# A Mamba and mixture-of-experts kernel: low parts in three operations, another order of low parts and products, and last products that begin on the high part

## The diff under test

GpSimd makes the low part of a weight block in three operations of 128 columns. In the loop it makes one due hidden low part before the weights' low parts and not after. VectorE, where two blocks are due in one step, alternates: a low part, a weighting, a low part, a weighting. The last block's hidden low part is made by VectorE alone. The last four down products wait only for the high part before their first two matmuls, and for the low part before their third. Ahead of the loop, ScalarE makes the second sequence's high parts before it keeps `x2`, and TensorE runs half step 11 before the second logits.

```diff
+ENDING = 4
...
-                pool.tensor_tensor(w_lo[:, at], staged(i), w_hi[:, at].bitcast(F32), ALU.subtract).then_inc(wlo_ready, 1)
+                for k in range(3):
+                    one = slice(k * P, k * P + P)
+                    ins = pool.tensor_tensor(w_lo[:, at][:, one], staged(i)[:, one], w_hi[:, at].bitcast(F32)[:, one], ALU.subtract)
+                ins.then_inc(wlo_ready, 1)
...
             for e in STEPS:
+                lows = [p for p in due(e, LOW) if p < NC - 1]
+                for p in lows[0:1]:
+                    hidden_low(p)
                 for i in splits_at(e):
                     low_part(i)
-                for p in due(e, LOW):
+                for p in lows[1:]:
                     hidden_low(p)
...
                 if i == 9:
+                    experts_high(1)
                     keep_x2(1)
-                    experts_high(1)
...
-                tt(h_lo[q % NH][:, HS:TB], h_t[q % NT][:, HS:TB], h_hi[q % NH][:, HS:TB].bitcast(F32), ALU.subtract).then_inc(lov_ready, 1)
+                own = slice(HS if q < NC - 1 else 0, TB)
+                tt(h_lo[q % NH][:, own], h_t[q % NT][:, own], h_hi[q % NH][:, own].bitcast(F32), ALU.subtract).then_inc(lov_ready, 1)
...
-                for p in due(e, LOW):
-                    hidden_low(p)
-                for p in due(e, 0):
...
+                lows, fresh = due(e, LOW), due(e, 0)
+                for k in range(max(len(lows), len(fresh))):
+                    for p in lows[k:k + 1]:
+                        hidden_low(p)
+                    for p in fresh[k:k + 1]:
+                        weighted(p)
...
-            half_step(10)
+            half_steps(10, SPLIT)
             logits_of(1)
-            half_step(11)
...
-                    pe.wait_ge(lop_ready, p + 1)
-                    pe.wait_ge(lov_ready, p + 1)
-                    three(down_ps[:, :], w_of(2, p), h_hi[p % NH][:, :], h_lo[p % NH][:, :], p == 0, p == NC - 1).then_inc(down_done, 1)
+                    wk, hi, lo = w_of(2, p), h_hi[p % NH][:, :], h_lo[p % NH][:, :]
+                    if p >= NC - ENDING:
+                        pe.wait_ge(hhi_ready, p + 1)
+                    else:
+                        pe.wait_ge(lop_ready, p + 1)
+                        pe.wait_ge(lov_ready, p + 1)
+                    pe.matmul(down_ps[:, :], wk[0], hi, start=p == 0, stop=False)
+                    pe.matmul(down_ps[:, :], wk[1], hi, start=False, stop=False)
+                    if p >= NC - ENDING:
+                        pe.wait_ge(lov_ready, p + 1)
+                        if p < NC - 1:
+                            pe.wait_ge(lop_ready, p + 1)
+                    pe.matmul(down_ps[:, :], wk[0], lo, start=False, stop=p == NC - 1).then_inc(down_done, 1)
```

More of the change, by code:

```diff
@@ L894, in hidden_low, with weighted @@
                     dve.wait_ge(down_done, q - NH + 1)
-                tt(h_lo[q % NH][:, HS:TB], h_t[q % NT][:, HS:TB], h_hi[q % NH][:, HS:TB].bitcast(F32), ALU.subtract).then_inc(lov_ready, 1)
+                own = slice(HS if q < NC - 1 else 0, TB)
+                tt(h_lo[q % NH][:, own], h_t[q % NT][:, own], h_hi[q % NH][:, own].bitcast(F32), ALU.subtract).then_inc(lov_ready, 1)
+            def weighted(p):
+                if p < SPLIT:
+                    dve.wait_ge(half_a, SPLIT + p + 1)
+                else:
+                    dve.wait_ge(a_ready, p - SPLIT + 1)
+                if p >= NT:
+                    dve.wait_ge(lop_ready, p - NT + 1)
+                    dve.wait_ge(lov_ready, p - NT + 1)
+                if p < SC:
+                    dve.tensor_copy(h_t[p % NT], a_t[p % NA]).then_inc(h_ready, 1)
+                else:
+                    dve.wait_ge(rwT_ready, 1)
+                    tt(h_t[p % NT], a_t[p % NA], rw_ps[:, :], ALU.mult).then_inc(h_ready, 1)
             for e in STEPS:
```

## What the kernel has to compute

```python
def _mlp(x, gw, uw, dw):
    return jax.nn.silu(x @ gw.T) * (x @ uw.T) @ dw.T
...
rw = _route(x, gate_w, gate_bias)
expert_out = jax.vmap(lambda gw_, uw_, dw_: _mlp(x, gw_, uw_, dw_))(Wg, Wu, Wd)
routed = jnp.einsum('eth,te->th', expert_out, rw)
shared = _mlp(x, Sg, Su, Sd)
out = (routed + shared).reshape(B, S, H)
```

## Where the time went without the edit

| what | value |
|---|---|
| median of 3 runs | 142.57 us (141.93 to 142.61) |
| the profiled execution, its time | 142.68 us |
| its span on the slowest core | 140.9 us (139.1 to 140.9 over the cores) |
| mean granted TensorE clock, both dies | 0.997 and 0.998 |
| TensorE matmul busy | 133.5 us (95%) |
| VectorE busy | 118.1 us (84%) |
| ScalarE busy | 96.4 us (68%) |
| GpSimd busy | 95.9 us (68%) |
| weight low parts on GpSimd (L369) | 46, mean 1042 ns |
| hidden low parts on GpSimd (L431) | 46, mean 693 ns |
| hidden low parts on VectorE (L895) | 46, mean 637 ns |

### One profiled run, no edit

How to read it: one execution, slowest core, us unless ns; L and a number is a source line. 1 busy time by engine, 2 the same in 40 slices (tenths; PEclk the granted TensorE clock), 3 DMA queues, 4 the chain that set the end, 5 groups by cost and what they waited for, 6 DMA issues and landing times.

```text
span 140.9 us, 2592 instructions; the slowest of 8 cores (139.1 to 140.9 us)
## 1 busy us (share of the span) xinstructions
PE 133.5 (95%) x715; PEld 109.8 (78%) x715; DVE 118.1 (84%) x275; ACT 96.4 (68%) x201; POOL 95.9 (68%) x139
## 2 busy tenths in 40 slices
PE   5989999999999899899999999999999999999990
PEld 4656777888998799588878888888888888888850
DVE  2673699779668359969999999999999999999962
ACT  0449894286576965577988885977797689766520
POOL 4449465747696870087669999879878978784340
PEclk9999999999999999999999999999999999999999
DMA  4876703400743430006105425233213000000002
GB/s 86 172 224 157 308 15 110 110 3 19 194 126 112 125 103 0 0 10 189 27 0 137 117 88 149 74 112 111 62 58 112 0 0 0 0 2 5 2 2 74
DMA packets 5633, 11.26 MB, mean 80 GB/s; under 512 B 882, under 2 KB 2418, under 8 KB 5618
## 3 DMA queue, kind: packets, MB, share of 16 engines
q1 hardware_dynamic: 4768, 10.04, 25.5%
q10 hardware_dynamic: 850, 1.05, 2.5%
HBM read 10.82 MB, written 0.26 MB: 79 GB/s over the span
## 4 chain that ended last, share of the span: by engine, by line
PE 72%; DVE 13%; issue 4%; POOL 4%; ACT 3%; POOLq 1%; DVEq 0%; ACTq 0%
PE bank L966 17%; PE bank L968 16%; PE bank L967 16%; PE bank L931 4%; PE bank L977 4%; PE bank L978 4%; DVE arena L748 3%; POOL arena L421 2%; DVE arena L916 2%; PE bank L1071 2%; DVE arena L853 1%; POOL h_lo L431 1%; PE bank L1062 1%; PE bank L1007 1%; ACT L556 1%
## 5 line engine op out<-in xcount | busy, mean ns | idle before, releaser
L369 POOL TENSOR_TENSOR w_lo<-w_stage,w_hi 128x384 fp32r<-128x384 f32 x46 | 47.4, 1042 | 23.5 <-ACT w_hi L463 22.5
L966 PE MATMUL bank<-x_hi,w_hi 128*128 128x512 f32 (+1 forms) x116 | 41.3, 356 | 0.7 <-DVE arena L748 0.7
L968 PE MATMUL bank<-x_lo,w_hi 128*128 128x512 f32 (+1 forms) x116 | 40.1, 345 | 0.0
L967 PE MATMUL bank<-x_hi,w_lo 128*128 128x512 f32 (+1 forms) x116 | 40.0, 345 | 0.0
L599 ACT ACTIVATE h_hi<-arena 128x512 fp32r<-128x512 f32 x46 | 28.6, 633 | 13.7 <-DVE arena L916 11.0
L431 POOL TENSOR_TENSOR h_lo<-arena,h_hi 128x208 fp32r<-128x208 f32 x46 | 31.4, 693 | 7.3 <-ACT h_hi L599 7.1
L916 DVE TENSOR_TENSOR arena<-arena,bank 128x512 f32<-128x512 f32 x44 | 28.7, 675 | 0.0
L895 DVE TENSOR_TENSOR h_lo<-arena,h_hi 128x304 fp32r<-128x304 f32 x46 | 28.2, 637 | 0.3 <-ACT h_hi L599 0.3
L966 PEld LDWEIGHTS bank<-x_hi,w_hi 128*128 128x128 f32 x116 | 21.9, 189 | 4.7 <-issue 1.6
L853 DVE TENSOR_TENSOR arena<-bank,arena 128x512 f32<-128x512 f32 x34 | 23.1, 679 | 1.4 <-PE bank L968 1.4
L968 PEld LDWEIGHTS bank<-x_lo,w_hi 128*128 128x128 f32 x116 | 21.9, 189 | 2.7
(11 more groups left out here) (149 smaller groups left out, 163.8 us busy)
## 6 DMA issues: line engine op xcount, KB each, us to landing
w_stage<-in_wall SPq DMA_DIRECT2D x23, 384.0 KB, 3.8
arena<-in_wc SPq DMA_DIRECT2D x2, 192.0 KB, 6.6
arena<-in_wc ACTq DMA_DIRECT2D x1, 384.0 KB, 8.2
arena<-in_wc ACTq DMA_DIRECT2D x1, 256.0 KB, 7.2
arena<-in_x SPq DMA_DIRECT2D x1, 128.0 KB, 3.3
arena<-in_x ACTq DMA_DIRECT2D x1, 128.0 KB, 3.6
arena<-in_wc ACTq DMA_DIRECT2D x1, 128.0 KB, 6.0
arena<-in_mo SPq DMA_DIRECT2D x2, 64.0 KB, 6.0
```

The lines of the kernel that those rows point to most:

```text
L369: pool.tensor_tensor(w_lo[:, at], staged(i), w_hi[:, at].bitcast(F32), ALU.subtract).then_inc(wlo_ready, 1)
L966: pe.matmul(o, wk[0], hi, start=first, stop=False)
L967: pe.matmul(o, wk[1], hi, start=False, stop=False)
L968: return pe.matmul(o, wk[0], lo, start=False, stop=final)
```

## Measured

The edit cost 0.88% of the run time.

The changed kernel takes 143.71 us, the median of four runs (143.46, 143.67, 143.75 and 146.20 us); the kernel before takes 142.44 us. Runs with one disturbed die, such as the one of 146.20 us, are left out of every ratio here, so a ratio can differ a little from the quotient of two medians. The ratio is 1.0088, with a 95% interval of 1.0057 to 1.0118: it is slower by about 1.25 us. The profiled execution took 143.46 us, with a span of 141.7 us on its slowest core (140.6 to 141.7), and the granted clock stayed at 1.0.

What follows compares the result with a forecast made beforehand. The prediction took TensorE to bound the expert loop. It summed minus 0.6 us at the end, plus 0.1 ahead of the routing and minus 0.2 from shorter VectorE waits to about minus 0.7: 141.9 us, range 141.0 to 143.0.

Steps and rivals of the forecast that it cites:

- The last products beginning on the high part, with the whole low part by VectorE, save 0.6 us: At the end: third product starts near 136.75 in place of 137.37, its low part taking VectorE about 0.8 us; 0.6 us off.
- A small fixed cost for each operation, zero to 0.3 us on the routing: Ahead of the routing: four blocks split in three take 0.4 to 0.8 us longer, putting zero to 0.3 us on the path.
- The loop keeps its time: Expert loop: TensorE is busy throughout 90 to 105 us, so VectorE or GpSimd changes can't shorten it, only lengthen it.
- the strongest way to the other side: Expert loop: GpSimd falls behind, TensorE waits for low parts, 1.5 us lost, giving 143.4 us; slower overall was given 0.13.
- A shorter wait of VectorE behind GpSimd's long operations gives 0.1 to 0.3 us: VectorE waits less behind GpSimd's long operations, which may bring the last high part forward by 0.1 to 0.3 us.
- The product moved ahead of the logits is given back as waiting: Ahead of the loop: the moved product fills a hole of TensorE that the routing then gives back as waiting.

## Looking back

### Why the prediction was wrong

**The main cause.** The kernel got slower because the low part of a weight block costs GpSimd about a third more in three operations than in one, and GpSimd has no room for it. With that split alone, and nothing else changed, the kernel took 144.80 us for 143.13, about 1.7 us more (ratio 1.0124). In the changed kernel GpSimd is busy for all of the 45 us from 75 to 120, TensorE waits for its low parts, and the loop, from the transposes of the routing weights to the last up product, takes 71.97 us for 70.50. Of that, 0.70 us is lost by 91 us, in and just behind a stretch in which GpSimd has three weight blocks for each two steps and was busy for 14.55 of 15 us already before, another 0.33 by 100 us, and the rest in later rounds of 4.82 us, where TensorE needs 4.76. Another 0.58 us comes from twelve operations ahead of the routing, behind which the routing's sums wait. Against these 2.05 us stand 0.88 us at the end, where TensorE now has its products ready without a gap. Not all of that is the new end's: with the split alone the end took 5.29 us for 5.64, probably because VectorE catches up while TensorE waits. The split is enough to slow the kernel, but undoing it alone isn't enough to mend it: the new orders of operations cost as well, as told below.

**"The last products beginning on the high part, with the whole low part by VectorE, save 0.6 us": right.** With the new end alone the kernel was 0.51 us faster (ratio 0.9964, 0.9938 to 0.9990), and its end took 4.95 us for 5.64. The time for VectorE's whole low part was taken too long, about 0.8 us scaled from 304 columns; it took 0.69. The gain holds only where VectorE arrives in time: with the new end and a new order on VectorE or on GpSimd, the end took 5.74 and 6.10 us.

**"A small fixed cost for each operation, zero to 0.3 us on the routing": mis-sized.** It was taken as 0.1 to 0.2 us a block, with no row behind it. Back to back and undisturbed, four blocks took 5.05 us in twelve operations for 3.89 in four, so a block costs 0.29 us more and an operation has a fixed 0.145 us. GpSimd had only 0.53 us of slack ahead of the sums, and they begin 0.58 us later after the scores. An operation of 384 columns takes 0.97 us and one of 128 takes 0.42, so a column costs (0.97 - 0.42) us / 256 = 2.1 ns. The Trainium skill gives about 2.6 cycles for each element of a two-input operation, with a clock of 1.2 GHz in its examples (GPSIMD Engine Reference, Elementwise — side-by-side cycle accounting), which makes an estimate of 2.2 ns a column. The trace agrees, with its 2.1 ns.

**"The loop keeps its time": the step that failed.** The prediction said that what happens to VectorE and GpSimd can't shorten the loop and can only lengthen it, and then put no such time into the sum. The likeliest case had nothing for the loop, and the way in which GpSimd falls behind, with 1.5 us lost, stood as the strongest way to the other side. It is what happened, at 1.47 us. The profile before held the numbers to see it, but not in the window that was read: from 90 to 105 us GpSimd was busy for 12.63 of 15 us with about six weight blocks in them, and 0.29 us more for each makes 14.4, which fits. From 75 to 90 us it was busy for 14.55 of 15 with about eight, and 0.29 us for each makes 16.9, which doesn't. With the split alone, TensorE lost nearly all of its time in the loop there: 1.04 of 1.21 us in one wait, until 88.19 us, on a core with the clock at 1.0. The extra time is more than the fixed costs because of collisions with VectorE: from 101 us on, in the changed kernel, a block in three operations takes 1.49 us from start to start, 0.23 above its 1.26 ahead of the loop. Of 68 such operations from 75 to 128 us, 23 are longer, 0.69 us or more for 0.46, each with a subtraction of VectorE under way when it starts: one collision for a block and not three.

**"A shorter wait of VectorE behind GpSimd's long operations gives 0.1 to 0.3 us": the mechanism is there, and is worth nothing while GpSimd is the slowest.** VectorE's low parts fell to 549 ns from 670 in the loop, and VectorE got idle time.

**The new orders were given no price, and they have one.** With everything changed but the split, the kernel took 143.65 us for 143.13, in spite of the faster end. VectorE's alternation with the new end cost a ratio of 1.0067, GpSimd's order with the new end 1.0082, where the new end alone stood at 0.9964: about 1.0 to 1.2% each, though on another chip and against other runs of the kernel before. In both the low parts of VectorE take longer (725 and 738 ns for 670), and VectorE needs 4.9 to 5.0 us for two steps for 4.74 before, which is above TensorE's 4.76. In the changed kernel this doesn't add up with the split: short operations of GpSimd relieve VectorE, and GpSimd sets the pace. So undoing the split alone doesn't bring back the kernel before, it hands the limit to VectorE. With the old orders, later rounds of GpSimd with the split took 4.76 us, and with the new ones 4.82; the split's loss in those rounds is one of the two together. How the changed kernel would do with the old orders was not measured; its loop of 71.97 us, beside 71.72 and 72.22 us on two cores with the split alone, suggests that little of it is theirs.

**"The product moved ahead of the logits is given back as waiting": nothing speaks against it.** No gain is to be seen. Of the four kernels measured on one chip, the scores ended at 47.83 and 47.66 us (the average over the cores) with the moves ahead of the loop and at 47.99 and 47.78 without, and from the start of the routing's sums to the transposes of the routing weights every kernel took 12.69 to 12.76 us. The moves were not measured by themselves.

### What to carry to other kernels

Where several engines each need nearly the same time for one round of a loop, work out that round for each of them from the trace before anything is split or reordered: here TensorE had 4.76 us, VectorE 4.74, and GpSimd some 4.0 (12.63 of 15 us), and the change brought GpSimd to 4.82. Do it for the fullest stretch too: earlier in the same loop GpSimd's round was 5.17 us, carried by its lead alone, and the split made it 6.67. Splitting an operation on GpSimd costs a fixed part for each piece (0.145 us here), so it pays only where GpSimd has the time or a consumer waits for the first piece; here nobody did, since the semaphore moved only after the third. An order on one engine is also a choice of what its operations run into on another, and wants a run by itself.

### What the hardware showed that was not expected

A subtraction of VectorE with both inputs in SBUF that starts while a GpSimd operation is under way ends 0.33 to 0.39 us after that operation, in the loops of all eight kernels: with VectorE's new order it took 1.20 us from 107.30 on, beside a GpSimd operation that ended at 108.16, for 0.46 us alone; in the kernel before one took 0.82 us, from 101.03 to 101.85, behind one that ended at 101.52. VectorE's multiplications with an input in PSUM took 0.67 to 0.69 us in every kernel. The reverse is seen as well: GpSimd's 128x384 operation takes 1.01 or 1.25 us, its 128x208 one 0.55 or 0.79, and its 128x128 one 0.46 or 0.69, the longer where a subtraction of VectorE is under way. The Trainium skill states this as a rule: VectorE with two SBUF inputs contends with a GpSimd instruction that reads SBUF, the port pair that they share is an exclusive lock, and the order of issue decides which of them blocks (SBUF — State Buffer, Who interferes with whom). The trace agrees, with 1.20 us for 0.46 on one side and 1.25 for 1.01 on the other. What was not expected is its size against the round of the loop: two orders of the same operations differ by 0.14 to 0.23 us of VectorE in 4.74 us, and that was the whole margin and more.
